# Attention and mixture of experts on one core: maxima from block-diagonal Q loaded from DRAM in chunk-interleaved token order

### What does this kernel compute?

```python
# B, T, D, H = 32, 256, 128, 16; DH = 8
xn = layernorm(x)
# attention
qkv = (xn @ Wqkv.T + bqkv).reshape(b, t, H, 3 * DH).transpose(0, 2, 1, 3)
q, k, v = split(qkv, 3, axis=-1)
q = q * rope + rotate(q) * (1.0 - rope)
k = k * rope + rotate(k) * (1.0 - rope)
att = einsum('bhtd,bhsd->bhts', q, k) / sqrt(DH)
att = softmax(where(causal, att, -inf))
y = einsum('bhts,bhsd->bhtd', att, v).transpose(0, 2, 1, 3).reshape(b, t, d) @ Wproj.T + bproj
# mixture of experts: 8 groups, 8 experts, top 2, capacity 64, FF = 512
dispatch, combine = routing(xn, w_router)
h = gelu(einsum('gech,ehf->gecf', einsum('gth,gtec->gech', xn, dispatch), wi))
out = einsum('gech,gtec->gth', einsum('gecf,efh->gech', h, wo), combine)
return x + y + out
```

### What was edited?

DRAM now keeps Q and K by side (the two heads of a head pair) in six slots of 64 rows (Q high, Q low and so on, with two of the four parts stored twice), so that three slots in a row are the 24 rows of one side of an operand. Inside a sequence the tokens are interleaved: token 64c + k lies at place 4k + c. The block-diagonal Q for the maxima is two heads by 64 queries and comes from DRAM by DMA (`qbd`), K for it too (`kpl`); TensorE reads both operands, and those of the scores, at a step of four elements. Per sequence there are seven tasks in place of eight, with 56 products of 5,120 columns in all in place of 60 of 4,608. All four operands are loaded per sequence and side, by the same form of DMA. The order of SyncE's loads and stores in the loop is new, and GpSimd sets four more buffers' worth of zeros at the start (`qbd`, `kpl`).

```diff
-        qk_dram = nc.dram_tensor("qk_parts", (PAIRS, 2, 4, P, T), F16, kind="Internal").ap()
-        m_dram = nc.dram_tensor("maxima", (2, 2, P, CH), F16, kind="Internal").ap()
+        qk_dram = nc.dram_tensor("qk_parts", (PAIRS, 2, SLOTS_QK, P // 2, PT), F16, kind="Internal").ap()
+        m_dram = nc.dram_tensor("maxima", (2, CH, 4, P), F16, kind="Internal").ap()
...
-        qb = [sb(f"qb{i}", [P, 2, G, T], F16) for i in range(2)]
-        kr = [sb(f"kr{i}", [P, 2, G, T], F16) for i in range(2)]
+        qbd = [sb(f"qbd{i}", [P, HP, 2, T], F16) for i in range(2)]
+        kpl = [sb(f"kpl{i}", [P, HP, T], F16) for i in range(2)]
         qm = [sb(f"qm{i}", [P, HP, T], F16) for i in range(2)]
-        kb = [sb(f"kb{i}", [P, HP, NKQ, 2, KQ], F16) for i in range(2)]
-        qbd = [sb(f"qbd{i}", [P, G, NCH, HG, CH], F16) for i in range(2)]
-        mx = sb("mx", [P, 2, G, NCH])
-        mx16 = sb("mx16", [P, 2, G * NCH], F16)
-        mxt = sb("mxt", [P, 2, CH], F16)
+        kb = [sb(f"kb{i}", [P, HP, 2, T], F16) for i in range(2)]
+        mx = sb("mx", [P, 2, HP, NKQ])
+        mx16 = sb("mx16", [P, 2, NKQ, CH], F16)
+        mxt = sb("mxt", [P, 2, CH, NKQ], F16)
...
+        def max_tile(t):
+
+            if t % 2 == 0:
+                chunk, pairs = (3, 2)[t // 4], range(t % 4 * 2, t % 4 * 2 + 4)
+                view = bank(3, 2).rearrange("p (h t) -> p h t", h=4)
+            else:
+                chunk, pairs = ((1, range(0, 4)), (1, range(4, 8)), (0, range(0, 8)))[t // 2]
+                view = bank(5).rearrange("p (h t) -> p h t", h=len(pairs))
+            return chunk, pairs, view
+
+        def block_weights(tile, rows, pr, c):
+
+            return tile[0:rows, pr].rearrange("p s (k c) -> p (s k) c", c=NKQ)[:, :, c]
+
+        def plain_columns(tile, rows, pr, c0, c1):
+
+            return tile[0:rows, pr].rearrange("p (k c) -> p c k", c=NKQ)[:, c0:c1, :]
+
+        def by_chunk(t):
+
+            return t.rearrange("p (b k c) -> p b c k", b=2, c=NKQ)
+
+        def in_order(t):
+
+            return t.rearrange("p (b c k) -> p b c k", b=2, c=NKQ)
...
-                    for b_ in range(2):
-                        sp.dma_start(qk_dram[bass.ds(n - 3, 1), b_].rearrange("a x p t -> p (a x) t"),
-                                     parts[v][:, :, b_ * T:(b_ + 1) * T]).then_inc(parts_stored[v], 16)
+                    for s in range(2):
+                        half = parts[v][P // 2 * s:P // 2 * s + P // 2]
+                        dst = qk_dram[bass.ds(n - 3, 1), s].rearrange("a x p t -> p (a x) t")
+                        sp.dma_start(dst[:, 1:5, :], half).then_inc(parts_stored[v], 16)
+                        sp.dma_start(dst[:, 0:6:5, :], half[:, 0:4:2, :]).then_inc(parts_stored[v], 16)
...
+                sp.dma_start(kpl[i][P - KQ:P].rearrange("p h t -> p (h t)"), a["kpick"][:, 0:HP * T]).then_inc(s_init, 16)
+                sp.dma_start(qbd[i][P - KQ:P].rearrange("p h s t -> p (h s t)"), a["qlate"]).then_inc(s_init, 16)
+                sp.dma_start(qm[i][P - KQ:P].rearrange("p h t -> p (h t)"), a["qlate"][:, 0:HP * T]).then_inc(s_init, 16)
+                sp.dma_start(kb[i][P - KQ:P].rearrange("p h s t -> p (h s t)"), a["kpick"]).then_inc(s_init, 16)
+                sp.dma_start(kb[i][PR_ROWS:PR_ROWS + 2].rearrange("p h s t -> p (h s t)"), a["kown"]).then_inc(s_init, 16)
...
+            def side_rows(pair, b_, s, first):
+
+                slots = qk_dram[pair, s, first:first + TERMS].rearrange("x (d h) t -> (x d) h t", h=HP) if isinstance(pair, int) else \
+                    qk_dram[bass.ds(pair, 1), s, first:first + TERMS].rearrange("a x (d h) t -> (a x d) h t", h=HP)
+                return slots[:, :, b_ * T:(b_ + 1) * T]
+
+            Q, K = 0, TERMS
+
+            def load_max_operands(n, b_):
+                for s in range(2):
+                    rows = slice(half_rows * s, half_rows * (s + 1))
+                    sp.dma_start(qbd[b_][rows, :, s, :], side_rows(n, b_, s, Q)).then_inc(qbd_loaded[b_], 16)
+                    sp.dma_start(kpl[b_][rows], side_rows(n, b_, s, K)).then_inc(kpl_loaded[b_], 16)
 
             def load_main_operands(n, b_):
-                for term, part in enumerate((Q_HI, Q_HI, Q_LO)):
-                    r0 = 2 * DH * term
-                    dst = qm[b_][r0:r0 + 2 * DH].rearrange("r h t -> r (h t)")
-                    sp.dma_start(dst, pair_rows(n, b_, part)).then_inc(qm_loaded[b_], 16)
-                for term, part in enumerate((K_HI, K_LO, K_HI)):
-                    for s in range(2):
-                        r0 = 2 * DH * term + DH * s
-                        dst = kb[b_][r0:r0 + DH, :, :, s, :].rearrange("r h c k -> r (h c) k")
-                        src = pair_rows(n, b_, part)[DH * s:DH * s + DH].rearrange("r (e k) -> r e k", k=KQ)
-                        sp.dma_start(dst, src).then_inc(kb_loaded[b_], 16)
+                for s in range(2):
+                    rows = slice(half_rows * s, half_rows * (s + 1))
+                    sp.dma_start(qm[b_][rows], side_rows(n, b_, s, Q)).then_inc(qm_loaded[b_], 16)
+                    sp.dma_start(kb[b_][rows, :, s, :], side_rows(n, b_, s, K)).then_inc(kb_loaded[b_], 16)
 
             sp.wait_ge(s_init, 16 * 10)
             norm(15, 1, 7)
-            sp.wait_ge(parts_stored[0], 32)
-            load_max_operands(0, 0)
+            sp.wait_ge(parts_stored[0], 64)
+            for b_ in range(2):
+                load_max_operands(0, b_)
             norm(16, 0, 8)
-            sp.wait_ge(parts_stored[1], 32)
-            load_max_operands(1, 1)
-            norm(17, 1, 8)
...
             def attend(n, u, h):
                 w = 1 - u
-                if within(n, 0, PAIRS - 2):
-                    hold(sp, qbd_done, 8 * (n + 1), seen_sp)
-                    hold(sp, mx_ps, 16 * (n + 1), seen_sp)
-                    load_max_operands(n + 2, u)
-                if within(n, 0, PAIRS):
-                    need(sp, sum_stored[u], 16 * h)
-                    sp.dma_start(x_res[u], pair_of(x_v, n)).then_inc(xres_in[u], 16)
-                for pair, v, hp in sent_beside(n, u, h):
-                    if isinstance(n, int) and pair == 0:
-                        sp.wait_ge(routed, 1)
-                    need(sp, scattered[v], 128 * hp)
-                    sp.dma_start(stage[v], xd[:, bass.ds(pair * TP, TP), :]).then_inc(stage_in[v], 16)
                 for b_ in range(2):
                     if within(n, 0, PAIRS - 1):
                         need(sp, s_ps, 3 * (STEPS * n + 2 * b_ + 2))
                         load_main_operands(n + 1, b_)
                     if within(n, -1, PAIRS - 1):
                         sp.wait_ge(mt_done, 2 * (n + 1) + b_ + 1)
-                        sp.dma_start(m_dram[w, b_], mxt[:, b_, :]).then_inc(m_out[b_], 16)
+                        sp.dma_start(m_dram[b_].rearrange("r a t -> a r t"), mxt[:, b_].rearrange("p q c -> p (q c)")).then_inc(m_out[b_], 16)
+                    if within(n, -1, PAIRS - 2):
+                        need(sp, mx_ps, TASKS * (2 * (n + 1) + b_ + 1))
+                        load_max_operands(n + 2, b_)
+                    if within(n, -1, PAIRS - 1):
                         sp.wait_ge(m_out[b_], 16 * (n + 2))
-                        rows = m_dram[w, b_].rearrange("(r s g i) q -> s r (g i q)", r=2, s=2, g=G)
-                        dst = qm[b_][PR_ROWS:PR_ROWS + 2].rearrange("s (r g) t -> s r (g t)", r=2)
-                        sp.dma_start(dst, rows).then_inc(m_in[b_], 16)
-                    if b_ == 0 and within(n, 1, PAIRS + 1):
-                        sp.wait_ge(res_done, 2 * n)
-                        sp.dma_start(pair_of(acc_v, n - 1), x_res[w]).then_inc(sum_stored[w], 16)
+                        rows = m_dram[b_, 0:HP].rearrange("r (s a) t -> s r (a t)", s=2)
+                        sp.dma_start(qm[b_][PR_ROWS:PR_ROWS + 2], rows).then_inc(m_in[b_], 16)
+                    if b_ == 0:
+                        if within(n, 0, PAIRS):
+                            need(sp, sum_stored[u], 16 * h)
+                            sp.dma_start(x_res[u], pair_of(x_v, n)).then_inc(xres_in[u], 16)
+                        for pair, v, hp in sent_beside(n, u, h):
+                            if isinstance(n, int) and pair == 0:
+                                sp.wait_ge(routed, 1)
+                            need(sp, scattered[v], 128 * hp)
+                            sp.dma_start(stage[v], xd[:, bass.ds(pair * TP, TP), :]).then_inc(stage_in[v], 16)
+                        if within(n, 1, PAIRS + 1):
+                            sp.wait_ge(res_done, 2 * n)
+                            sp.dma_start(pair_of(acc_v, n - 1), x_res[w]).then_inc(sum_stored[w], 16)
...
-            def max_task(n, v, t, loads):
-
-                b_, i, view = task_view(t)
-                if t % NCH == 0:
-                    pe.wait_ge(qbd_done, 8 * n + 4 * (b_ + 1))
+            def max_task(n, b_, t):
+
```

(170 more changed lines are left out.)

24 lines of the change are left out of this document (2 added, 22 removed).

### Where does the old version spend its time?

How to read it: one execution, slowest core, us unless ns; L and a number is a source line. 1 busy time by engine, 2 the same in 40 slices (tenths; PEclk the granted TensorE clock), 3 DMA queues, 4 the chain that set the end, 5 groups by cost and what they waited for, 6 DMA issues and landing times.

```text
span 619.7 us, 19904 instructions
## 1 busy us (share of the span) xinstructions
PE 482.5 (78%) x7206; PEld 379.3 (61%) x7206; DVE 387.8 (63%) x940; ACT 315.0 (51%) x536; POOL 298.5 (48%) x294
## 2 busy tenths in 40 slices
PE   3999996349869988888779869878798786987640
PEld 2545552237758777677668758767686664976540
DVE  3688775779977987688667876876586511222120
ACT  4677772206656665465555555655465573433300
POOL 5588885400003843352351542547757740565562
PEclk9999998558998999799898998997798998999985
DMA  5577778733343354344254255255454332878855
GB/s 169 157 202 207 210 222 179 207 83 80 87 82 90 78 140 123 86 121 117 57 148 119 56 131 138 59 139 138 99 137 101 94 97 65 199 162 184 210 91 148
DMA packets 149635, 80.77 MB, mean 130 GB/s; under 512 B 66033, under 2 KB 136387, under 8 KB 149268
## 3 DMA queue, kind: packets, MB, share of 16 engines
q1 hardware_dynamic: 140888, 75.88, 47.0%
q0 software_dynamic: 8704, 4.32, 5.1%
HBM read 52.12 MB, written 30.08 MB: 133 GB/s over the span
## 4 chain that ended last, share of the span: by engine, by line
SPq 27%; DMA 24%; issue 16%; PE 12%; POOL 11%; DVE 6%; ACT 2%; POOLq 1%; ACTq 0%; DVEq 0%
SPq L399 15%; DMA sum_rows<-xn,meta_i 10%; DMA maxima<-mxt 7%; SPq L393 4%; POOL shared L1097 4%; PE PS L609 4%; DVE mx L1007 3%; POOL parts L1100 3%; PE PS L555 2%; PE PS L587 2%; SPq L384 2%; POOL slot_rows L1160 2%; SPq L387 2%; DMA kb<-kown 2%; PE PS L584 1%
## 5 line engine op out<-in xcount | busy, mean ns | idle before, releaser
L1007 DVE TENSOR_REDUCE mx<-PS 128x4 f32<-128x1024 f32 (+7 forms) x256 | 185.1, 752 | 74.7 <-PE PS L557 73.0
L1160 POOL DMA_INDIRECT slot_rows<-stages x128 | 126.4, 987 | 43.0 <-issue 41.6
L555 PE MATMUL PS<-kr,qbd 96*128 96x224 f16 (+6 forms) x896 | 114.7, 228 | 23.7 <-DVE mx L1007 12.1
L584 PE MATMUL PS<-qm,kb 128*128 128x64 f16 x768 | 97.9, 200 | 32.8 <-DMA qm<-maxima 28.1
L557 PE MATMUL PS<-kr,qbd 128*128 128x32 f16 x1024 | 107.0, 185 | 1.4 <-issue 0.9
L778 ACT ACTIVATE shared<-PS 128x1024 f32<-128x1024 f32 x64 | 65.5, 1023 | 83.0 <-PE PS L584 82.9
L1107 POOL TENSOR_TENSOR shared<-shared,b_all 128x512 f32<-128x512 f32 x16 | 20.3, 1268 | 175.8 <-DMA shared<-x 175.8
L555 PEld LDWEIGHTS PS<-kr,qbd 96*128 96x128 f16 x896 | 81.2, 104 | 36.9 <-DVE mx L1007 15.6
L788 ACT ACTIVATE shared<-PS 128x1024 f32<-128x1024 f32 x64 | 65.6, 1024 | 54.7 <-PE PS L599 53.3
L609 PE MATMUL PS<-shared,vp 128*32 128x256 f32 (+3 forms) x2048 | 92.5, 326 | 0.0
L584 PEld LDWEIGHTS PS<-qm,kb 128*128 128x128 f16 x768 | 66.1, 103 | 39.2 <-issue 31.5
(11 more groups left out here) (106 smaller groups left out, 739.9 us busy)
## 6 DMA issues: line engine op xcount, KB each, us to landing
qk_parts<-parts SPq DMA_DIRECT2D x32, 256.0 KB, 2.7
qb<-qk_parts SPq DMA_DIRECT2D x48, 128.0 KB, 2.5
kr<-qk_parts SPq DMA_DIRECT2D x48, 128.0 KB, 2.8
qm<-qk_parts SPq DMA_DIRECT2D x96, 64.0 KB
kb<-qk_parts SPq DMA_DIRECT2D x192, 32.0 KB
stages<-xd SPq DMA_DIRECT2D x16, 268.0 KB, 3.8
x_in<-x SPq DMA_DIRECT2D x16, 256.0 KB, 3.2
xd<-xn SPq DMA_DIRECT2D x16, 256.0 KB, 3.3
```

The source lines that it names most:

```text
L555: nc.tensor.matmul(view[:, g, 0:CH * i], qbd[b_][0:KR_ROWS, g, i].rearrange("p h q -> p (h q)"), kr[v][0:KR_ROWS, b_, g, 0:CH * i], start= ...
L584: ins = nc.tensor.matmul(dst[:, 0:KQ], kb[b_][:, pr, c].rearrange("p s k -> p (s k)"), qm[b_][:, pr, q0:q0 + KQ], start=True, stop=True)
L1007: nc.vector.reduce_max(mx[:, b_, :, i], view[:, :, 0:CH * (i + 1)], AX).then_inc(mx_done, 1)
L1160: nc.gpsimd.indirect_dma_start(slot_dram, bass.IndirectOffsetOnAxis(ap=stage[v].bitcast(I32)[:, t, ROW + c:ROW + c + 1], axis=0), stage[v] ...
```

### What were the times without the change?

| what | value |
|---|---|
| median of 3 runs | 621.01 us (615.66 to 622.6) |
| the profiled execution's own time | 621.49 us |
| span of the profile | 619.7 us |
| TensorE busy | 482.5 us (78%) |
| VectorE busy | 387.8 us (63%) |
| ScalarE busy | 315.0 us (51%) |
| GpSimd busy | 298.5 us (48%) |
| SyncE queue's share of the chain of waits | 27% |
| granted TensorE clock, 190 to 250 us, 310 to 370 us | 1.00, 0.94 |

### Faster or slower?

The kernel now needs 21.7% more time.

The changed kernel takes 753.99 us (median of 4, 752.96 to 756.38) against 620.59 us for the kernel before: ratio 1.217, 95% interval 1.209 to 1.225, slower by 133 us where 37 us of gain were forecast. The profiled execution has a span of 752.7 us, against 619.7 us.

The account below looks back on a forecast made before the run. The prediction took SyncE's queue to bound the attention loop from about n = 3, with TensorE next. Gaining 45 us, less 5.4 zeroing, 3 to 5 stores and 3 patterns, plus about 5 back, netted about 37: 584 us, range 562 to 610.

Parts of the forecast that it names:

- 37 us of gain: Whole kernel: 45 us gained in the attention loop, less the costs of zeroing, stores, patterns; about 37 us net.
- 20.3 us per pair: Attention loop: with the queue unbound, TensorE sets the pace at 20.3 us per pair of sequences, against 24.1 before.
- the strongest way to end slower: Attention loop: four-element steps halve TensorE's float16 rate, adding 8.5 us per pair, ending near 710 us; slower: 0.12.
- the queue's term: SyncE queue in the attention loop: sixteen loads replace 24 per pair, so it needs 15 to 17 us per pair.
- twelve pairs at 3.8 us: Attention loop: some 12 queue-bound pairs each save 3.8 us, 45 us gained.
- The terms of the first stage: Ahead of the loop: zeroing 5.4 us, stores 3 to 5, larger patterns 3, fewer issues give about 5 back.
- the larger and more numerous stores: First stage, nearly full: stores of the parts grow by half and double in number, costing 3 to 5 us.
- the larger patterns: Larger patterns were to cost 3 us.
- 5 us were to come back: Ahead of the first pair: fewer issues give about 5 us back.
- The zeroing of the new tiles: Start of the kernel: zeroing qbd and kpl ahead of GpSimd's first sum costs 5.4 us.

### Why was the prediction wrong?

**The main cause.** In the changed kernel TensorE reads the streaming operand of every float16 product at a step of four elements, 8 bytes, because tokens of a sequence are interleaved by chunk. At 2.4 GHz that halves the rate: 64 columns take 0.06 us in place of 0.03. With this one read made contiguous, and all else of the change left in, the time fell from 753.99 to 618.44 us (the tokens of Q and K then no longer match, so this kernel serves for timing only); with a step of two elements it was 616.06 us. With the weights contiguous and the streaming operand still stepped it was 729.86 us, and a pair of sequences still took 29.6 us. The 20,480 columns of a pair of sequences are 320 times 64, and 320 times 0.03 us is 9.6 us; a pair took 30.6 us with the step and 20.9 us without.

The Trainium skill (SBUF — State Buffer, section Door 1: The DMA port swizzle, the note on cachelines) says that accesses to the same 16-byte line keep full bandwidth if there are at least two per line, and names 8 as the stride that is free for bf16. The runs do not agree: a step of four 2-byte elements puts two accesses in each 16 bytes and halved the rate of the moving operand, and only the step of two was free. By that page's rule the changed kernel would have taken about 618 us, an estimate, which is what it took without the step.

**The step that failed.** The forecast took 20.3 us per pair from a stretch of the kernel before at full clock (20.2 us; two of VectorE's spreads lay on its chain of waits, 0.55 and 0.37 us, and not one as it said), subtracted and added the work of VectorE, and left TensorE's price per column as it was. But in every row it drew on the float16 operands were contiguous; no row priced the stepped read. The price stood in the text as the strongest way to end slower, as half the rate, 28.8 us per pair and 710 us, with a chance of 0.12 for any slower end. (By its own terms 584 us and 16 times 8.5 us make 720.) That mechanism was right and its size nearly so, 30.6 us per pair; the chance was much too small, given that no row supported either side. Nor was this the only step that failed: with the read contiguous the kernel took 618.44 us, as long as the kernel before and still above the range of 562 to 610 us. The queue and the first stage, below, make up the rest.

**What was right, and the queue's term.** The loop before was held by SyncE's queue (24.1 us a pair, chain nearly all DMA issues and the round trip of the maxima), and sixteen loads of the new form in place of 24 take it off the limit, but only just: with contiguous streaming reads a pair took 20.9 us over four pairs, with TensorE as the largest part of the chain, against a forecast of 20.3. The forecast had the queue need 15 to 17 us per pair, at 0.6 to 0.7 us a load; a load took 0.79 us and all issues of a pair 20 us.

From the first score product to the last output product the loop took 383.7 us before, 491.5 after, and 356.3 with that read contiguous. So the rest of the change gains 27 us in the loop, where 45 were expected, twelve pairs at 3.8 us. The twelve pairs behind the stretch at 20.2 us took 286.3 us before (217.20 to 503.52 us) and 254.9 us with the read contiguous (246.11 to 500.98 us): 23.9 and 21.2 us each, so they saved 2.6 us and not 3.8, 31 us in all. One of them took 25.0 us, late in the loop. The other 4 us were lost ahead of these pairs and behind them.

**The terms of the first stage were mis-sized.** The first score product starts at 164.4 us after, 137.0 us before: 27.4 us, where the forecast had 6 to 8 net. GpSimd's sums show where. Timeline of ScalarE and GpSimd, kernel before, 48 to 56 and 48 to 62 us:

```profile
51.11 1.14 ACT L737 CAST parts<-shared 128x512 f16<-128x512 f32 x2
```
```profile
48.49 2.50 POOL L1097 TENSOR_TENSOR shared<-shared 128x512 f32<-128x512 f32 x2
51.81 2.28 POOL L1100 TENSOR_TENSOR parts<-shared,parts 128x512 f16<-128x512 f32 x2 [0.81 <-ACT parts L737]
54.12 2.50 POOL L1097 TENSOR_TENSOR shared<-shared 128x512 f32<-128x512 f32 x2
```

The same of the kernel after, 48 to 58 and 48 to 64 us:

```profile
51.48 2.51 ACT L734 CAST parts<-shared 128x512 f16<-128x512 f32 x2
```
```profile
49.06 2.59 POOL L1078 TENSOR_TENSOR shared<-shared 128x512 f32<-128x512 f32 x2 [0.71 <-DVE shared L837]
52.90 2.59 POOL L1081 TENSOR_TENSOR parts<-shared,parts 128x512 f16<-128x512 f32 x2 [1.26 <-ACT parts L734]
56.20 2.58 POOL L1078 TENSOR_TENSOR shared<-shared 128x512 f32<-128x512 f32 x2 [0.70 <-DVE shared L837]
```

Two casts take 2.51 us in place of 1.14, since ScalarE now writes float16 at a step of four, and GpSimd's two subtractions 2.59 in place of 2.28. They lie one behind the other in the round of a pair, which grows from 5.6 to 7.1 us; from GpSimd's first sum to its sum for the fifteenth pair it is 100.8 us in place of 80.3. With all tokens kept in order (a kernel that took 642.76 us; it stores the maxima by four DMAs in place of one, which put the queue back at its limit, 23.8 us a pair), the cast took 0.62 us again and that stretch 83.7 us, with the 50% larger stores still in: so the stepped writes of ScalarE and GpSimd cost about 17 of these 20.5 us. Not all of it stood on the path: the first score product came 11.0 us earlier than in the changed kernel, at 153.35 us. The stepped writes had no term in the forecast at all.

Along the queue the 27.4 us are these. The loads of the constant patterns, which stand behind the stores of the first stage, start at 108.23 us after and 89.25 us before, 19.0 us later; with the tokens in order they started at 95.69 us, so 12.5 of the 19.0 us are the stepped writes, and the larger and more numerous stores are the likely cause of the other 6.4, where 3 to 5 were forecast. From there until the queue goes on it took 18.6 us in place of 14.5, 4 us for the larger patterns, where 3 were forecast. The rest of the way to the first score product took 37.5 us in place of 33.3, where 5 us were to come back: twenty loads at 0.79 us and sixteen stores of the parts stand there, in place of thirty lighter loads and eight stores. The zeroing of the new tiles, priced at 5.4 us, cost nothing: GpSimd's first sum started at 18.1 us after and 18.8 us before, and had waited for its input both times.

**The ledger.** Of the 133.0 us between the two spans, 27.4 lie ahead of the first score product, 107.8 in the attention loop, and -2.1 behind it (rounded). Making the streaming read contiguous takes back 135.1 us of the loop; the start stays at 163.7 us.

**What stays open.** In the changed kernel the granted clock in the loop was 0.81 to 0.89, and between 330 and 420 us two of a pair's four weighted sums took 2.29 us in place of 1.22; with the streaming read contiguous or at a step of two the clock was 1.00. That is worth about 2 us per pair, two times 1.07 us. The lower clock came with the slow read (0.83 to 0.91 with contiguous weights too), but the slow read does not come from it: the products lie as far apart at a granted clock of 1.00. Why the clock fell was not tried. In the two kernels that wait for SyncE's queue it was 0.91 to 0.94 (before, 280 to 480 us) and 0.89 to 0.94 (all tokens in order, 270 to 450 us). With contiguous weights and the slow read the loop was 13.2 us shorter than in the changed kernel; how much of that is the weights and how much the clock is open. A kernel with the in-order layout, but with the maxima stored by one DMA, was not tried either, so no kernel with the right scores was shown to gain from the change.

### What carries over to other kernels?

Before a layout is changed to make DMAs fewer or larger, price the reads and writes of every engine that touches it: here one streaming operand stepped by four cost 135 us and the stepped writes of ScalarE and GpSimd some 11 us, against 27 us that the rest of the change gained in the loop. A term that no row of the profile prices is not a remote rival: give it a chance that says so, and time one product at the new step by itself if that is to be had. A gain that frees one queue is capped by the next limit close behind: with contiguous reads the queue needed 20 us of the 20.9 us of a pair and TensorE was busy for 91% of the time.

### What did the runs show of the hardware?

- The moving operand of a float16 product at a step of 8 bytes gives 64 columns in 0.06 us (0.94 ns a column), whether the clock is at 2.4 or at 1.2 GHz (rows at a granted clock of 1.00 and 0.50); at a step of 4 bytes 64 columns take 0.03 us at 2.4 GHz, as when contiguous.
- Weights at a step of 8 bytes left the rate of the products as it was: the load shows a mean of 116 ns in place of 101, and with a contiguous streaming operand the products behind it start 0.03 us (64 columns) and 0.06 us (128) apart, as with contiguous weights.
- ScalarE's cast of 128x512 from float32 to float16 took 0.62 us with contiguous writes and 1.39 us at a step of 8 bytes; GpSimd's subtraction of the same size, reading and writing so, 1.16 and 1.35 us.
- SyncE took 0.79 us to issue a load of 24 rows of 8 pieces of 512 bytes, and 0.80 us for the same load in pieces of 128 bytes: four times as many pieces did not change it.
